# Key tiles ahead of late dots, shift dots and column sums spread over the attention, fillers moved out of the convolution

### Which function is being tuned?

```python
mod = (silu(c) @ wmod).reshape(2, 6, 1, 512)
sa, ca, ga, sb, cb, gb = (mod[:, i] for i in range(6))   # SHIFT1 SCALE1 GATE1 SHIFT2 SCALE2 GATE2
ga = (2 * (ga >= 0) - 1) * maximum(abs(ga), 0.25)        # gb likewise
h = layernorm(x) * (1 + ca) + sa
q, k, v = split(conv1d(h, conv_w, taps=3, 512 -> 3 * 128) + conv_b)
# 16 heads of 64, blocks of 128 tokens, causal within a block
p = softmax(mask((q @ wq + bq) / 8 @ (k @ wk + bk).T))
x = x + ga * ((p @ (v @ wv + bv)) @ wo + bo) @ proj_w + ga * proj_b
h = layernorm(x) * (1 + cb) + sb
x = x + gb * (h @ (ffn_w * group_scales).T)              # 512 x 512
```

### What does the change do?

The loads of the second scale and of the second shift change places. On VectorE the key tiles 2 and 4 are copied ahead of the first late dot, three GATE1 dots follow key tile 5, the SCALE2 dots come earlier and the SHIFT2 dots later, among the maxima; the seventh maximum stands before the copy of the transposed group 3. The first part of the column sums (`fold_columns`) moves from ScalarE to VectorE, `fold_rows` on TensorE from behind `outputs(0)` to behind the first output product, with its bank changed from 5 to 1. GpSimd's order changes with it. The second projection uses bank 5 in place of 7 and waits for the low columns. Six fillers inside the convolution are gone, and two are added at the start.

```diff
--- before.py
+++ after.py
@@ -228,13 +228,13 @@
             return [(heads, bank[6])] if u < UNITS - 1 else [(heads[:HB // 2], bank[6]), (heads[HB // 2:], bank[3])]
 
 
-        WO_BANK, PROJ_BANK, FFN_BANK = 0, [[1], [2, 7]], [[6], [0, 7]]
+        WO_BANK, PROJ_BANK, FFN_BANK = 0, [[1], [2, 5]], [[6], [0, 7]]
 
         def x1_bank(b, d):
 
             return bank[((4, 5), (3, 4))[b][d // 2]][:, blk(d % 2)]
 
-        STAT_BANK, FOLD_BANK = [3, 5], 5
+        STAT_BANK, FOLD_BANK = [3, 5], 1
         RAW, RAW_LOW, HI, LOW = slice(0, 33, 16), 24, slice(16, 33, 8), 0
 
         def both(c):
@@ -275,8 +275,8 @@
             sp.dma_start(w16[:, :, :], ffn_w).then_inc(ffn_in, 16)
             load_late(GATE1)
             sp.dma_start(w_qkv[:, 2, :], wqkv[:, 2, :]).then_inc(wqkv_in[2], 16)
+            load_late(SCALE2)
             load_late(SHIFT2)
-            load_late(SCALE2)
             sp.dma_start(wo_w[:, :, :], wo).then_inc(wo_in, 16)
             sp.dma_start(pw_raw[:, :], proj_w).then_inc(pw_in, 16)
             sp.dma_start(pb_rows[:, :], proj_b.to_broadcast((P, D))).then_inc(pb_in, 16)
@@ -462,14 +462,14 @@
             scale_product(2)
             scale_product(3)
             normalise(1)
+            normalise(2)
             gate_projection()
+            normalise(3)
             fold_scales()
-            fold_columns()
-            normalise(2)
-            normalise(3)
             normalise(4)
             gate_bias()
             normalise(5)
+            fold_columns()
             normalise(6)
             residual_bias(0)
             pool.wait_ge(last_norm_done, 1)
@@ -589,15 +589,6 @@
                     act.wait_ge(part_product, n + 1)
                     w = late_w[:, LATE_SLOT[SCALE2], d, :]
                     nc.scalar.activation(w, w, ACT.Copy, accum_out=modc[:, SCALE2, d:d + 1]).then_inc(dot_done[SCALE2], 1)
-
-            def fold_columns():
-
-                act.wait_ge(fold_zeros, 1)
-                act.wait_ge(dot_done[SCALE2], DT)
-                act.wait_ge(dot_done[SHIFT2], DT)
-                for c, times, plus in ((0, -1.0, -1.0), (1, 1.0, 0.0)):
-                    nc.scalar.activation(fold_c[:, :, both(RAW)[c]], modc[:, (SCALE2, SHIFT2)[c], :].unsqueeze(2).to_broadcast((P, DT, 3)),
-                                         ACT.Copy, bias=plus, scale=times).then_inc(fold_first, 1)
 
             def high_columns(b, e):
 
@@ -846,6 +836,15 @@
                 dve.wait_ge(ag2, b + 1)
                 nc.vector.tensor_scalar(vare[:, k:k + 1], mv[:, k, 1:2], EPS, None, ALU.add).then_inc(var2, 1)
 
+            def fold_columns():
+
+                dve.wait_ge(fold_zeros, 1)
+                dve.wait_ge(dot_done[SCALE2], DT)
+                dve.wait_ge(dot_done[SHIFT2], DT)
+                for c, times, plus in ((0, -1.0, -1.0), (1, 1.0, 0.0)):
+                    nc.vector.tensor_scalar(fold_c[:, :, both(RAW)[c]], modc[:, (SCALE2, SHIFT2)[c], :].unsqueeze(2).to_broadcast((P, DT, 3)),
+                                            times, plus, ALU.mult, ALU.add).then_inc(fold_first, 1)
+
             def fold_out():
                 dve.wait_ge(fold_ready, DT)
                 nc.vector.tensor_copy(fold_sum[:, :], bank[FOLD_BANK][0:FOLD, :]).then_inc(fold_copied, 1)
@@ -872,55 +871,58 @@
             for m in range(3):
                 conv_out(m)
             keys(0)
-            for d in range(DT):
-                scale_ffn(d)
+            scale_ffn(0)
+            scale_ffn(1)
+            keys(2)
+            scale_ffn(2)
+            scale_ffn(3)
+            keys(4)
             late_dot(GATE1, 0)
-            keys(2)
-            late_dot(GATE1, 1)
-            late_dot(GATE1, 2)
-            keys(4)
-            late_dot(GATE1, 3)
             maxima(0)
             maxima(1)
             keys(5)
+            late_dot(GATE1, 1)
+            inverses(0)
+            late_dot(GATE1, 2)
+            late_dot(GATE1, 3)
             gate(GATE1, 0)
-            inverses(0)
-            late_dot(SHIFT2, 0)
-            late_dot(SHIFT2, 1)
-            late_dot(SHIFT2, 2)
             keys(6)
-            late_dot(SHIFT2, 3)
+            late_dot(SCALE2, 0)
             keys(7)
-            late_dot(SCALE2, 0)
+            late_dot(SCALE2, 1)
             inverses(1)
             prob_columns(0)
-            late_dot(SCALE2, 1)
             maxima(2)
             maxima(3)
             prob_columns(1)
             inverses(2)
+            late_dot(SHIFT2, 0)
             maxima(4)
+            inverses(3)
+            late_dot(SHIFT2, 1)
             maxima(5)
-            inverses(3)
-            fold_out()
             prob_columns(2)
             inverses(4)
-            late_dot(GATE2, 0)
+            late_dot(SHIFT2, 2)
+            maxima(6)
             prob_columns(3)
-            maxima(6)
             inverses(5)
             maxima(7)
+            late_dot(SHIFT2, 3)
+            fold_columns()
             prob_columns(4)
             inverses(6)
             prob_columns(5)
-            late_dot(GATE2, 1)
+            fold_out()
+            late_dot(GATE2, 0)
             inverses(7)
             last_normalise()
+            late_dot(GATE2, 1)
             late_dot(GATE2, 2)
-            late_dot(GATE2, 3)
             residual(0)
             norm2_statistics(0)
             low_columns(0, range(DT))
+            late_dot(GATE2, 3)
             residual(1)
             norm2_statistics(1)
             low_columns(1, range(DT))
@@ -946,7 +948,7 @@
                     nc.tensor.matmul(b[:, :], zeros[:, 0:P], zeros[:, :], start=True, stop=True)
 
             pe.wait_ge(zeros_done, 1)
-            keep_clock(10, bank[FILL_BANK])
+            keep_clock(12, bank[FILL_BANK])
             pe.wait_ge(ones_done, 1)
             pe.wait_ge(scale_row_in, 16)
             for d in range(DT):
@@ -999,7 +1001,6 @@
                     pe.wait_ge(ht_done, 3 * d + n + 2)
                     for m in range(3):
                         conv_product(d, i, m)
-                keep_clock(2, bank[d])
 
             def direct_products(d, m):
                 pe.wait_ge(edge_done, 2 * d + 2)
@@ -1014,7 +1015,6 @@
 
             pe.wait_ge(cw2_in[0], 16)
             direct_products(2, 0)
-            keep_clock(2, bank[0])
             direct_products(3, 0)
             summed_products(2, 0)
             summed_products(3, 0).then_inc(conv_ready, 1)
@@ -1140,6 +1140,7 @@
                 if b == 1:
 
                     pe.wait_ge(x1_done, 1)
+                    pe.wait_ge(h2_lod, DT)
                 for n, ns in enumerate(COLUMN_PARTS[b]):
                     nc.tensor.matmul(bank[PROJ_BANK[b][n]][:, 0:ns.stop - ns.start], yT[:, blk(b)], pw_gated[:, ns],
                                      start=True, stop=True).then_inc(pj_ready, 1)
@@ -1215,24 +1216,23 @@
             scores(2)
             pe.wait_ge(ga_done, 1)
             outputs(0)
-            pe.wait_ge(pt_done, 2)
-            for d in range(DT):
-                fold_rows(d)
             transpose_probs(2)
             scores(3)
-            pe.wait_ge(fold_copied, 1)
             transpose_probs(3)
             transpose_probs(4)
             outputs(1)
             pe.wait_ge(wo_in, 16)
             pe.wait_ge(exp_done, 5)
             out_product(0, 0)
+            pe.wait_ge(exp_done, 6)
+            for d in range(DT):
+                fold_rows(d)
             transpose_probs(5)
             out_product(0, 1)
-            pe.wait_ge(exp_done, 6)
             outputs(2)
             transpose_probs(6)
             transpose_probs(7)
+            pe.wait_ge(fold_copied, 1)
             project(0)
             outputs(3)
             for e in range(2):
```

### Where does the old version spend its time?

The page is one execution under the profiler, slowest core; times in us unless marked ns, Lnnn a source line. Parts: engine busy times, 40 slices in busy tenths (PEclk is TensorE's granted clock), DMA queues, the critical chain, the costliest instruction groups (busy, mean ns, idle before and its releaser), DMA issues.

```text
span 70.3 us, 1448 instructions; the slowest of 8 cores (68.5 to 70.3 us)
## 1 busy us (share of the span) xinstructions
PE 62.6 (89%) x435; PEld 46.4 (66%) x435; DVE 51.5 (73%) x153; ACT 42.2 (60%) x144; POOL 33.3 (47%) x74
## 2 busy tenths in 40 slices
PE   3999998799997999909999999999999999999900
PEld 1324584799986998706646777767788599769600
DVE  3059449999748949379999699876969787398570
ACT  0779507383962237700799998997597855264420
POOL 5863930000438700570045989559867887424000
PEclk9999999999999999999999999999999999999999
DMA  0879899989999999999998971000000000000142
GB/s 5 193 230 273 279 349 324 328 282 325 346 335 333 338 338 322 322 364 352 318 272 191 274 297 65 9 0 0 0 0 9 0 0 0 0 0 5 68 151 80
DMA packets 3757, 12.96 MB, mean 184 GB/s; under 512 B 547, under 2 KB 803, under 8 KB 3238
## 3 DMA queue, kind: packets, MB, share of 16 engines
q1 hardware_dynamic: 3456, 12.72, 56.1%
q10 hardware_dynamic: 294, 0.16, 0.8%
HBM read 12.35 MB, written 0.52 MB: 183 GB/s over the span
## 4 chain that ended last, share of the span: by engine, by line
PE 49%; DMA 29%; SPq 12%; DVE 3%; issue 2%; ACT 1%; DVEq 0%
DMA late_w<-mod_late 29%; PE bank L1089 6%; PE bank L1120 6%; PE bank L1133 6%; PE bank L1102 5%; PE bank L1070 5%; PE bank L1056 4%; SPq L256 3%; PE bank L1178 3%; SPq L268 3%; PE bank L1084 3%; PE bank L1171 3%; PE bank L1144 2%; SPq L274 2%; SPq L259 2%
## 5 line engine op out<-in xcount | busy, mean ns | idle before, releaser
L568 ACT ACTIVATE mod_area<-bank,neg_max 128x128 f32<-128x128 f32 x32 | 11.4, 391 | 1.4 <-DVE neg_max L813 1.4
L437 POOL TENSOR_TENSOR mod_area<-mod_area,row_inv 128x512 f32<-128x512 f32 x7 | 7.3, 1040 | 7.9 <-DVE row_inv L817 7.9
L987 PE MATMUL bank<-k_area,cw 128*128 128x128 f32 x72 | 10.1, 276 | 0.7 <-ACT k_area L528 0.7
L697 DVE SCALAR_TENSOR_TENSOR late_w<-late_w,bank 128x512 f32<-128x512 f32 x14 | 9.2, 677 | 1.5 <-DMA late_w<-mod_late 1.5
L987 PEld LDWEIGHTS bank<-k_area,cw 128*128 128x128 f32 x72 | 9.2, 192 | 1.7 <-issue 1.1
L946 PE MATMUL bank<-zeros 128*128 128x512 bf16 x18 | 6.8, 519 | 1.2 <-DVE zeros L710 1.2
L1056 PE MATMUL bank<-c,w_qkv 128*128 128x256 f32 x32 | 7.7, 382 | 0.0
L568 ACT ACTIVATION_READ_ACCUMULATOR mod_area<-bank,neg_max 128x1 f32 x32 | 7.4, 231 | 0.0
L1056 PEld LDWEIGHTS bank<-c,w_qkv 128*128 128x128 f32 x32 | 5.9, 190 | 1.8 <-issue 1.0
L352 POOL TENSOR_TENSOR u_sum<-cw 128x256 f32<-128x256 f32 x3 | 2.3, 756 | 10.0 <-DMA cw<-conv_w 10.0
L697 DVE SCALAR_TENSOR_TENSOR mod_area<-mod_area,bank 128x512 f32<-128x512 f32 x8 | 5.5, 682 | 1.5 <-DMA mod_area<-mod 1.5
(11 more groups left out here) (145 smaller groups left out, 139.7 us busy)
## 6 DMA issues: line engine op xcount, KB each, us to landing
late_w<-mod_late SPq DMA_DIRECT2D x4, 1024.0 KB, 23.8
mod_area<-mod SPq DMA_DIRECT2D x4, 512.0 KB, 10.7
w_qkv<-wqkv SPq DMA_DIRECT2D x3, 512.0 KB, 16.7
cw<-conv_w SPq DMA_DIRECT2D x2, 576.0 KB, 10.1
cw<-conv_w SPq DMA_DIRECT2D x3, 384.0 KB, 14.3
xr<-x SPq DMA_DIRECT2D x2, 256.0 KB, 3.6
w<-ffn_w SPq DMA_DIRECT2D x1, 512.0 KB, 18.2
wo_w<-wo SPq DMA_DIRECT2D x1, 512.0 KB, 23.8
```

The costliest lines, as they stand in the source:

```text
L437: nc.gpsimd.tensor_tensor(p, p, row_inv[:, w, :].unsqueeze(2).to_broadcast((P, HB, P)), ALU.mult).then_inc(norm_done, 1)
L568: ins = nc.scalar.activation(prob[:, w // 2 % 2, (w % 2) * HB + k, :], heads_of(s_bank(w))[:, k, :], ACT.Exp, bias=neg_max[:, w, k:k + 1], ...
L697: nc.vector.scalar_tensor_tensor(out=weights, in0=weights, scalar=times, in1=bank[SILU_BANK][:, :], op0=ALU.mult, op1=ALU.mult, accum_out= ...
L987: return nc.tensor.matmul(conv_part(m, i), weights, ht[:, d, i, :], start=d == 0 and i == DIRECT0, stop=d == DT - 1, skip_group_check=True)
```

### What were the times without the change?

| | before |
|---|---|
| median time, 2 runs | 72.84 us (72.26 to 73.42) |
| the profiled execution: time, span of its slowest core | 72.06 us, 70.3 us |
| spans of the 8 cores | 68.5 to 70.3 us |
| TensorE busy | 62.6 us (89%) |
| VectorE busy | 51.5 us (73%) |
| ScalarE busy | 42.2 us (60%) |
| GpSimd busy | 33.3 us (47%) |
| chain that ended last, by engine | TensorE 49%, DMA 29%, sync queue 12%, VectorE 3% |

### Faster or slower?

The kernel now needs 1.8% more time.

| | before | after |
|---|---|---|
| median of all executions | 72.42 us (10) | 74.98 us (11) |
| lowest | 71.59 us | 73.38 us |
| ratio of the times | 1 | 1.018, 95% interval 1.011 to 1.025 |
| span of the median core, profiled execution | 69.3 us | 71.2 us |
| last TensorE work of the median core | 65.69 us | 67.50 us |

The kernel became slower, by about 1.3 us (0.0179 x 72.4); whether by more than 2% the interval leaves open. In 8 of the 11 executions after, one core had a span of 73.0 to 73.8 us while the median core had about 71.1 us; the ratio leaves those executions out, the median of 74.98 us does not.

A forecast was written before the change was run, and what follows sets the result against it. TensorE bounds the kernel from the first scores on. Earlier scores (-1.1), idle TensorE (+1.0) and the last normalisation (+0.2) sum to about +0.1 us; it took the middle of two measured times, 72.8 us, range 71.4 to 74.1.

The forecast's parts named there:

- the kind that the prediction had counted as lost: New waits on TensorE ahead of the second output unit, about 1.0 us, and around the last normalisation, another 0.2 us.
- The early key tiles let the scores start 1.1 us sooner.: Before the scores: keys 2 and 4 ahead of the dot start them near 30.45 us, not 31.55, gaining 1.1 us.
- The fillers bring nothing.: Convolution, ahead of 22.70 us: TensorE waits there anyway for VectorE's weights, so the products end at the same time.
- the prediction's slower way: Two added fillers push the first stage, or TensorE's clock falls where fillers were: up to 74.3 us; over 2% slower 0.15.
- About 1.0 us of idle TensorE ahead of the second output unit.: Moved column sums, gated projection between normalisations 2 and 3, and shift dot with seventh maximum together idle TensorE about 1.0 us.
- Another 0.2 us around the last normalisation.: On VectorE, the column sums' copy and a dot ahead of the last normalisation add 0.2 us to the path.
- Nothing is lost between the first scores and the first product of probabilities and values.: First scores to first output product: the prediction names no loss here and its sum has no term for it.

### Why the kernel became slower, and the prediction missed

**Main cause.** The largest single loss is a standstill of VectorE behind GpSimd. Two steps of the first gate, on 128x4 values, took 1.14 and 1.18 us in place of 0.15 and 0.16 us, because they fell under GpSimd's two 128x512 products. TensorE then waited 0.67 us for the gate and 0.34 us for the last key tile. The change made its stretch from the first scores to the last matmul 2.79 us longer (35.27 to 38.06 us, median of the cores). With the fillers as before the change it was 38.05 us; with one wait added to that, which keeps GpSimd's products behind the gate, it fell to 36.74 us, the median time from 75.11 to 73.70 us and the lowest from 73.65 to 72.36 us. That is 1.31 us of the 2.79 us.

The Trainium skill, SBUF — State Buffer, section Who interferes with whom, says that a VectorE instruction with two SBUF inputs contends with a GpSimd instruction that reads SBUF, that a tensor_scalar can do so as well in a two-port mode, and that the one that comes second is blocked for the whole of the other. By that rule each gate step lasts until the running product ends, and the trace agrees: steps ending at 36.62 and 37.83 us, products at about 36.57 (half of the two) and 37.81 us. In which mode the first step ran no run here shows.

**The rest of the 2.79 us.** Gating the projection between normalisations 2 and 3 was worth 0.33 us: with it ahead of normalisation 2 the stretch was 36.41 us. The order of VectorE's maximum, column-sum copy and GATE2 dot was worth 0.33 us: 36.08 us with both turned back. The last 0.81 us are left with the column sums in their new place; waits of 0.48 and 0.52 us of TensorE stand there, which the kernel before does not have. That the sums' place is their cause is read from these waits; no run put the sums back. These 1.47 us are of the kind that the prediction had counted as lost.

**Step by step.**
- *The early key tiles let the scores start 1.1 us sooner.* Right in kind, too large for the chip: the figure came from the slowest core, which had waited 1.62 us, while the others had waited between nothing and 1.46 us. The median core gained 0.68 us by the whole change. With the key tiles early alone in the kernel before, the ratio was 1.004 (1.000 to 1.008): TensorE then waited 0.24 to 0.54 us for ScalarE's copies of the values on every core, and on three cores 0.69 to 1.09 us more for the second scale's load by way of GpSimd. The slowest core before started its scores 1.61 us sooner and ended its last matmul at 66.64 us in place of 66.69 us.
- *The fillers bring nothing.* Right in time. Taken out alone they gave 0.998 (0.994 to 1.003), and put back into the changed kernel they left the stretch at 38.05 us. Not right for the clock: in both profiled executions without them in the convolution one core had a granted clock of 0.50 (1.2 GHz) from 22 to 24 us, as the prediction's slower way has it. The 1.00 it started from was read for 40 to 50 us alone; before the change core 2 had 0.58 from 8 to 12 us.
- *About 1.0 us of idle TensorE ahead of the second output unit.* Right in place, a little small: without the column sums the stretch from the first to the second product of probabilities and values grew by 1.3 us.
- *Another 0.2 us around the last normalisation.* 0.41 us on the stretch that ends behind it, less 0.2 us won on the stretch ahead.
- *Nothing is lost between the first scores and the first product of probabilities and values.* This is the step that failed, unsaid in the prediction: its sum of -1.1 + 1.0 + 0.2 us has no term for that stretch, and it grew by 1.26 us (12.54 to 13.80). The prediction took the gate's steps to cost what they had cost where GpSimd stood idle, and did not ask what the change of the loads' order would make GpSimd do at that time.

With the measured terms the median core's last matmul moves by about -0.7 + 2.8 = +2.1 us; read directly it moved by 1.81 us (65.69 to 67.50), since medians of parts need not add up. The time moved less, by about 1.3 us, because it is the slowest core's, and before the change the slowest core lay further behind: 1.0 us above the median core in the profiled execution, 0.5 to 0.8 us in the three executions after that have no late core.

That the forecast of 72.8 us lies only 0.6 us below the lowest time after is in part luck: it started from 72.84 us, the middle of two times, while ten executions have a median of 72.42 us, from which the sum gives 72.5 us.

The measured median, 74.98 us, lies above the range given, 71.4 to 74.1 us (which leaves out even the 74.3 us of the prediction's own slower way), by the one late core of most executions; those without it took 73.38 to 73.62 us. In the profiled execution after, that core is the one with the clock of 0.50, and it started its query products at 27.43 us where the median core starts them at 25.04 us. Putting the fillers back kept a late core (median 75.11 us of 4) but not this way of losing time: the granted clock was 1.00 in its convolution, and TensorE's first products behind the ten fillers at the start took 1.88 and 2.08 us in place of 1.02 and 1.10 us. Why a late core comes so much more often after the change is not settled.

### What carries over to other kernels?

When a load or an engine's work is moved earlier, look up what the other engines do at its new time, not only who needs it: a chain of tiny VectorE steps can be held to the length of every large GpSimd instruction that runs beside it. A wait that keeps GpSimd behind such a chain cost it 0.96 us and gave 1.3 us. A wait removed on the slowest core is worth its length only where the next dependencies, here ScalarE's copies and a load, have slack on all cores. And useful work that fills a wait, such as column sums laid into a normalisation's latency, may not be free to move although its own length stays the same; the 0.81 us left here are read that way, not shown.

### What did the hardware show unexpectedly?

- The length of a VectorE instruction under GpSimd's products does not follow its size: 128x4 steps took 1.14 and 1.18 us there and 0.16 us elsewhere. Dots with 128x512 operands, one of them in PSUM, took 0.67 and 0.68 us on core 0 at 34.15 and 34.75 us, beside GpSimd's normalisation from 34.32 to 35.36 us, no longer than usual. GpSimd was not held: its two products took 2.49 us under the gate and 2.50 us apart from it.
- TensorE's first products can run at about half their rate where the row of the granted clock shows 1.00: in the changed kernel with the fillers back, four products took 2.08 us from 7.37 us on core 7 and 1.10 us on core 0, and the clock from 5 to 8 and from 8 to 12 us stands at 1.00 for both. On core 1 of that execution the same four took 1.78 us, and there the row shows 0.94 and 0.62.
- The granted clock fell in a convolution without fillers, behind two short waits. Core 3 after:

```profile
19.00:22.00 3.00, 2.13 (x14) 1.81 (x15) 1.98 (x4) 1.47 (x5) 2.05 (x3) 0.97 1.00 328
22.00:24.00 2.00, 2.00 (x11) 2.00 (x11) 1.52 (x6) 0.37 (x1) 1.85 (x4) 0.50 1.05 379
24.00:26.00 2.00, 2.00 (x15) 2.00 (x14) 0.12 (x1) 0.16 (x1) 0.52 (x4) 0.69 1.00 334
```

  TensorE had waited 1.26 us at 19.02 us and 0.85 us at 21.26 us. Core 0 waited 0.60 and 0.80 us at the same places and kept the full clock.
